# Two transformer layers: repeated waits left out, and four scratch buffers for the masked maxima

**Trace summary.** One profiled execution on the slowest core, in us unless ns is written; L12 is line 12 of the kernel. 1 busy time (PEld: TensorE's weight loads), 2 busy tenths in 40 slices (PEclk: granted clock), 3 DMA queues, 4 the chain that ended last, 5 costly groups with the idle time before them and its releaser, 6 DMA issues. The chain is left out here.

```text
span 952.8 us, 17035 instructions
## 1 busy us (share of the span) xinstructions
PE 850.6 (89%) x5944; PEld 551.9 (58%) x5944; DVE 670.6 (70%) x1576; ACT 420.9 (44%) x624; POOL 236.4 (25%) x280
## 2 busy tenths in 40 slices
PE   4688989889848898989799999999999999999997
PEld 3478778788746787776544444444444444444445
DVE  5653755737667766657577888888888888898723
ACT  3231332314123222323245654566755666666683
POOL 2751643626234423332110110001000111100011
PEclk9899989999878999999889999999999999999999
DMA  9000000000045211154322431413202321331001
GB/s 309 11 0 1 0 1 1 1 1 1 1 159 201 93 66 68 66 139 137 100 58 68 98 76 31 106 45 78 57 23 62 95 69 49 75 78 49 20 3 45
DMA packets 30338, 60.63 MB, mean 64 GB/s; under 512 B 3568, under 2 KB 12528, under 8 KB 29232
## 3 DMA queue, kind: packets, MB, share of 16 engines
q1 hardware_dynamic: 30256, 59.54, 22.2%
HBM read 40.65 MB, written 18.74 MB: 62 GB/s over the span
## 5 line engine op out<-in xcount | busy, mean ns | idle before, releaser
L1260 DVE TENSOR_REDUCE mxp<-bank 128x1 f32<-128x512 f32 x384 | 248.0, 686 | 38.1 <-PE bank L813 34.3
L1002 ACT ACTIVATE pr<-pairA 128x1024 f32<-128x1024 f32 (+1 forms) x160 | 150.2, 939 | 162.1 <-PE pairA L833 148.8
L853 PE MATMUL bank<-pr,vv 128*32 128x256 f32 (+1 forms) x2304 | 194.4, 382 | 0.9 <-ACT cxT L1012 0.9
L1405 POOL TENSOR_SCALAR_AFFINE_SELECT pr<-pr 128x256 f32<-128x256 f32 x128 | 50.5, 406 | 427.0 <-ACT pr L1002 427.0
L1265 DVE CUSTOM_DVE_ANT_0 junk<-bank,cmask 128x128 bf16<-128x128 f32 (+3 forms) x256 | 118.9, 487 | 40.1 <-PE bank L813 38.7
L1002 ACT ACTIVATE pr<-pairB 128x1024 f32<-128x1024 f32 (+2 forms) x160 | 135.9, 849 | 6.5 <-PE pairB L833 6.5
L813 PE MATMUL bank<-ks,qs_early 63*128 63x512 f32 (+3 forms) x264 | 91.5, 437 | 5.6 <-DVE mxp L1260 3.0
L853 PEld LDWEIGHTS bank<-pr,vv 128*32 128x32 f32 x2304 | 52.0, 109 | 72.3 <-issue 49.2
L813 PEld LDWEIGHTS bank<-ks,qs_early 63*128 63x128 f32 x264 | 41.6, 187 | 57.8 <-issue 55.7
L813 PE MATMUL bank<-ks_late,qs_late 63*128 63x512 f32 (+2 forms) x200 | 71.2, 421 | 3.4 <-DVE mxp L1260 2.0
L1362 POOL TENSOR_TENSOR hT<-hr,hT 128x512 fp32r<-128x512 f32 x36 | 46.3, 1288 | 97.4 <-ACT hT L920 97.4
(11 more groups left out here) (164 smaller groups left out, 1383.0 us busy)
## 6 DMA issues: line engine op xcount, KB each, us to landing
scr_q<-qks SPq DMA_DIRECT2D x24, 256.0 KB
scr_k<-qks SPq DMA_DIRECT2D x24, 256.0 KB
qs_early<-scr_q SPq DMA_DIRECT2D x44, 126.0 KB
ks_late<-scr_k SPq DMA_DIRECT2D x10, 512.0 KB
ks<-scr_k SPq DMA_DIRECT2D x8, 384.0 KB
ks_late<-scr_k SPq DMA_DIRECT2D x8, 384.0 KB
ks<-scr_k SPq DMA_DIRECT2D x6, 512.0 KB
qs_late<-scr_q SPq DMA_DIRECT2D x20, 126.0 KB
```

Source lines behind the costliest of these rows:

```text
L853: mm = pe.matmul(bank[0][32 * c:32 * c + 32, lo - hf * 2 * P:2 * P], vv[:, kt, 2 * p + e, :], pr[:, g % 4, e, lo:(hf + 1) * 2 * P], start= ...
L1002: act.activation(pr[:, g % 4, :, off:], gu[g % 2][:, :, off:], ACT.Exp, scale=QK_SCALE)\
L1260: dve.tensor_reduce(to, scores[:], AX_X, ALU.max).then_inc(S["mx_red"], 1)
L1405: pool.affine_select(out=square, in_=square, compare_op=ALU.is_ge, fill=0.0, base=0, pattern=[[0, 2], [1, P]], channel_multiplier=-1).then ...
```

**Old kernel.**

| | before |
|---|---|
| time, median of 3 runs | 953.98 us (953.58 to 954.11) |
| profiled execution: own time, span | 954.48 us, 952.8 us |
| mean granted TensorE clock | 0.964 |
| TensorE matmul busy | 850.6 us (89%) x5944 |
| TensorE weight load busy | 551.9 us (58%) |
| VectorE busy | 670.6 us (70%) x1576 |
| ScalarE busy | 420.9 us (44%) x624 |
| GpSimd busy | 236.4 us (25%) x280 |
| all instructions | 17035 |

**Task.**

```python
xn = layernorm(x)
q = (xn @ W_q.T), c = xn @ W_dkv.T, k = c @ W_uk.T, v = c @ W_uv.T      # per head: 16 columns
scores = einsum('bhqd,bhkd->bhqk', q, k)                                  # 2048 x 2048 per head (B=1, S=2048)
attn = softmax(where(causal, -inf, scores) / sqrt(16))
x = x + (einsum('bhqk,bhkd->bhqd', attn, v) @ W_o_w.T + W_o_b) + ffn(xn)
```

**Change tried.** TensorE waits for the stacks once a step instead of before each `mx` product, and for the row of maxima before the first `sx` of a step alone. A `pv` step off the diagonal waits for its exponential only where an earlier `sx` hasn't waited for it. On VectorE the masked maxima write `junk` in four buffers in turn, chosen by their own count, and from the fifth on every second one waits for the masked maximum three before in that count; before, each waited for the maximum two units before, of either kind.

```diff
-        junk = sb("junk", [P, 2, BLK], BF16, early, RIGHT)
+        junk = sb("junk", [P, 4, BLK], BF16, early, RIGHT)
...
                 elif kind == "mx":
...
-                    wait_stacks(pe, j, p)
+                    if (i, c, e) == (0, 0, 0):
+                        wait_stacks(pe, j, p)
...
                     _, j, p, kt = step
...
-                    wait_row(pe, TURN[j, p])
+                    if kt == 0:
+                        wait_row(pe, TURN[j, p])
...
                     own = ("sxd" if kt >= TPB * j else "sx", j, p, kt)
                     g = at["s_done", own] - 1
...
-                    wait(pe, "p_masked" if own[0] == "sxd" else "p_exp", own)
+                    if own[0] == "sxd":
+                        wait(pe, "p_masked", own)
+                    elif g + 1 > scores - 2:
+                        wait(pe, "p_exp", own)
...
+            covered = []
             for step in plan:
...
-                        if units >= 2:
-                            dve.wait_ge(S["mx_red"], units - 1)
-                        dve.tensor_tensor_reduce(junk[:, units % 2, 0:w], scores[:, 0:w], cmask[:, BLK - w:], 1.0, 0.0,
+                        if len(covered) >= 4 and len(covered) % 2 == 0:
+                            wait(dve, "mx_red", covered[-3])
+                        covered.append(step)
+                        dve.tensor_tensor_reduce(junk[:, len(covered) % 4, 0:w], scores[:, 0:w], cmask[:, BLK - w:], 1.0, 0.0,
                                                  ALU.add, ALU.max, to).then_inc(S["mx_red"], 1)
```

**Forecast.** TensorE was taken to set the pace in the second layer's causal attention, busy 310.4 of 320 us. 954.0 less 2.3 us of freed idle time and 0.2 us elsewhere gave 951.5 us, range 944.0 to 954.8.

**Effect.** The kernel now needs 1.0% less time.

| | before | after |
|---|---|---|
| time, median | 953.58 us (953.47 to 954.11, 5 runs) | 944.90 us (941.86 to 946.90, 5 runs) |
| ratio, 95% interval | | 0.9895 (0.9873 to 0.9917) |
| profiled execution: own time, span | 954.48, 952.8 us | 946.90, 945.1 us |
| mean granted clock of it | 0.964 | 0.962 |
| all instructions | 17035 | 15986 |

A forecast was written before the change was run, and what follows sets the result against it.

The forecast's parts named there:

- a wait that can really hold still standing behind each dropped one: TensorE's maxima and score products: dropped waits long met, a bank or exponential wait remains; only sequencer time gained, 2.3 us.
- some 1,080 waits dropped on TensorE: Second layer's causal attention: TensorE loses 608 waits for stacks, 288 for the row of maxima, nearly all 192 undiagonal value waits.
- the gaps before the weight loads: Before the maxima's products: 124.1 us of "issue", mostly under running matmuls, taken as the array's order, not the sequencer's.
- TensorE's idle time: In 500 to 880 us TensorE idles 11.7 us in all; an estimated fifth, 2.3 us, is freed.
- VectorE's waits hide under the maximum before: Masked maxima on VectorE: 0.47 us apart though each 0.55 us long, so dropping their waits saves nothing.
- Its way to more gain: Issue gaps before the maxima's products are the sequencer's: 20 ns on each of 608, 12 us, giving 942 us.
- Its way to a loss: Tighter products lose clock: a tenth less over some 60 us costs about 6 us, giving 957.5 us; slower at all 0.09.

**Why the direction was right and the size wrong.**

The prediction said 951.5 us, a gain of 2.5 us; 944.90 us was measured, a gain of 8.7 us. The time lies just inside the stated range, 944.0 to 954.8 us, and the direction came out as forecast, but the gain came by another way than the one the forecast rested on, so that much was luck. The main cause of the measured gain is the hand-off from VectorE to TensorE. The maxima's products wait for a bank that a maximum must free. In the kernel before, that wait was a separate instruction ahead of the weight load, and the load, which carried the long-met wait for the stack, started about 116 ns after VectorE's signal; after, the load carries the bank's wait itself and starts 52 ns after it. About 100 of the 640 loads moved from the one group to the other, and about 40 of the 640 score loads started some 60 ns sooner behind an exponential (of those 95 to 165 ns behind, 62 before and 19 after). Putting the two waits of each pair in the other order, with none left out and VectorE untouched, took the time from 954.26 to 948.17 us (0.9920, 0.9889 to 0.9951), beside 945.63 us (0.9908, 0.9878 to 0.9938) for the whole change on the same chip.

Point by point:

- The prediction had a wait that can really hold still standing behind each dropped one in the maxima and the scores, and so a gain of only the sequencer's time where the array had run dry of instructions. This is the step that failed: it put the hand-off at nothing. It took the order of the waits from the source. In the machine's order the holding wait came first and the dropped one was carried by the load behind it, so the separate instruction lay between release and load. With the bank's wait alone moved, at the same count of 17035 instructions, the kernel took 947.83 us beside 953.61 us (0.9944, 0.9924 to 0.9964).
- It counted some 1,080 waits dropped on TensorE. The trace has 919 instructions fewer there: 608 before the maxima's products, 288 before the scores and 23 before products of values. The others of the value products had been carried by the weight load itself and were no instructions to begin with.
- It took the gaps before the weight loads, 124.1 us put down to "issue", as the array's order. That was wrong for about a sixth of them: 51 of the 303 gaps, 20.1 us, belong to loads that started 95 to 130 ns behind VectorE's signal, and after the change 50 such loads start 30 to 70 ns behind it. Even there most of the gap stays; what went is some 60 ns at its end. The other gaps were not shown to be anything else than it said.
- It bounded the gain by TensorE's idle time, 11.7 us in the middle, and freed a fifth of it, 2.3 us. The idle time did fall by about that: over the same matmuls, 2310 to 5610 in order, it went from 12.1 to 10.1 us. But the bound was the wrong one, as these matmuls took 402.0 us for 407.0, and the other 3.0 us came out of what the profile shows as busy (394.9 to 391.9 us). The Trainium skill, Perfetto Trace Analysis, section "Tensor Engine Instruction (MATMUL, LD_WEIGHTS)", says that a matmul's end is computed from the instruction's size; the two traces are in keeping with it, as the busy share of this stretch hardly moved (97.0 to 97.5%) while 5.0 us were gained.
- It said that VectorE's waits hide under the maximum before, so that the masked maxima save nothing. Right: with the four scratch buffers and VectorE's fewer waits alone, the kernel took 954.15 us beside 953.61 us (1.0008, 0.9987 to 1.0029).
- Its way to more gain was the sequencer's time after all, 20 ns on each of 608 waits, 12 us. That more gain was possible was seen, but with the wrong mechanism: the cost is about 60 ns on the 100 that held, and close to nothing on the others.
- Its way to a loss was that the tighter products lose clock. No run showed it: the median granted clock was 0.9655 over 14 executions of the whole change and 0.962 over 48 of the kernel before.

The size, as an estimate from counts in the part of the attention that was at full clock (matmuls 2310 to 5610): with the bank's wait alone moved, 90 loads left the group 95 to 130 ns behind VectorE (127 to 37), at 62 ns each 5.6 us, and 4.0 us were gained, so over a quarter was caught up elsewhere. With the part on scores and values alone, 18 score loads started some 60 ns sooner, 1.1 us, and 1.1 us were gained. Of the 7.7 us by which the spans of the kernels before and after differ, 5.0 us lie in that part. The rest lies outside: 1.2 us before the 1980th matmul, where the attention has hardly begun and nothing that runs was changed (the eight traces, whose matmuls up to there are the same, spread from 427.8 to 431.6 us), and 1.6 us after the 5610th. There the clock was at half for 3.4 us in the trace before and not in that after. The five traces with such a drop took 45.1 to 45.6 us for this end, the three without it 44.0 to 44.3 us. The line of the last stage shows it for the kernel before:

```profile
880.00:953.00 73.00, 63.66 (x587) 34.63 (x581) 35.00 (x115) 44.59 (x68) 9.46 (x24) 0.98 0.08 23
```

and for the kernel after:

```profile
880.00:945.00 65.00, 56.70 (x533) 30.14 (x531) 29.85 (x104) 40.94 (x63) 8.51 (x22) 1.00 0.06 18
```

A linear fit over 106 executions of all kernels, with one offset for each kernel and one slope on the mean clock (about 5 us for each hundredth), puts the whole change at 7.0 us (about 1 us either way), the order alone at 5.3 (1.2) and VectorE's part at -0.8 (1.0), as gains at equal clock. What stays open is the 1.7 us (1.3 either way) between the order alone and the whole change in that fit: in the part at full clock they differ by only 0.5 us, and no run tells whether it is the smaller number of instructions elsewhere or chance.

**What to carry to other kernels.**

Look at which wait the instruction itself carries and which stands apart: the one that can still hold belongs on the instruction, the long-met one ahead of it, or nowhere. To price such a change, count the hand-offs that are held (the spread of delays behind the releaser has a sharp peak) and multiply by the hand-off's difference; neither the number of waits dropped nor the idle time of an engine whose busy time is modelled gives the size. Idle time put down to "issue" before loads can hide a wait that the view doesn't name, as in 51 of 303 gaps here; how long after the releaser's signal the load starts tells which.

**What the runs showed of the hardware.**

- A separate wait of TensorE takes 51 ns in its record, held or not (1206 of the 1220 before the change), and a held load started 116 ns after VectorE's signal with it against 52 ns without: 64 ns for each held hand-off. The Trainium skill, Perfetto Trace Analysis, section "Sequencer-only Instruction (DRAIN, etc)", shows such an instruction's wait outside its recorded time and the fetch of the next one only behind it; the traces agree: in the hand-off from a masked maximum the record starts 40 ns after the end of the read that signals it, and the load 76 ns after the record's start.
- The same separate wait off a held hand-off cost next to nothing: the whole change, with 919 fewer of them on TensorE, took 0.5 us less than the order alone over matmuls 2310 to 5610 (402.0 and 402.5 us).
- The granted clock was worth as much as the change in single executions: with it at half (1.2 GHz) for 30.7 us in the attention, the 330 matmuls from number 2970 took 54.4 us where 41.3 us were needed at full clock (2.4 GHz) in the kernel with the bank's wait first. The engine had been 58.25 of 60 us busy in the stretch before it fell.
